# Three moves at the attentions' edges: gate products, centred values, early expert inputs

### What does this kernel compute?

```python
# layer 2, attention: input and forget gates from query, key and value side by side (key = value = context)
gate_in = jnp.concatenate((q, k, v), axis=-1)
ig = gate_in @ igate_kernel + igate_bias
fg = gate_in @ fgate_kernel + fgate_bias

# layer 3, attention: retention with 16 heads of 8 features, no softmax
v = jnp.einsum('bld,hde->bhle', value, W_V)
sim = jnp.einsum('bhnd,bhsd->bhns', q, k) * _decay_mask(L, H)[None]
ret = jnp.einsum('bhns,bhsd->bhnd', sim, v)
mu = ret.mean(axis=-1, keepdims=True)          # over the 8 features of a head
var = ret.var(axis=-1, keepdims=True)
ret = (ret - mu) / jnp.sqrt(var + GN_EPS)
gate = jax.nn.silu(query @ g_w.T + g_b)
out = ret * gate @ out_w.T + out_b

# layer 3, feed-forward: four layers of four dense experts
xhat = layernorm(x)
xe = xhat[None] * g[:, None, None, :] + b[:, None, None, :]
h = gelu(xe @ w1 + b1)                          # 128 -> 512
y = h @ w2 + b2                                 # 512 -> 128
```

### Which lines change?

Three edits. The gates' products with the context (CT) are put ahead of the wait for XT, and the loop over products is now outside the loop over the two batches. In the last attention the values are centred per head right after they are made (step `vc`), and the three steps that centred the result (`rn0` to `rn2`) are gone. The inputs of the first two experts are made in a step of their own (`xe0`) ahead of `hq` of the other half; the first two hidden products follow the transposition at once, and `lg`, and `hg` of the other half, come after them. The rest of ORDER is as before.

```diff
@@ ORDER, last attention and first experts, cut to the words around the changes @@
-... att3.0: gate ffn2.1: u8 u9 ...
+... att3.0: gate vc ffn2.1: u8 u9 ...
-... ret7 tok3 rn0 rn1 rn2 rn3 rn4 rn5 rn6 rn7 ...        (both halves)
+... ret7 tok3 rn3 rn4 rn5 rn6 rn7 ...
-... att3.1: hx k att3.0: p5 p6 att3.1: hq v hg moe0.0: head lg wt h00 h01
-h02 h03 h10 h11 xe2 h12 att3.1: gate off0 diag0 diag1 off1 diag2 moe0.0: h13 ...
+... att3.1: hx k att3.0: p5 p6 moe0.0: xe0 att3.1: hq v moe0.0: head h00 h01 lg att3.1: hg
+moe0.0: wt h02 h03 h10 h11 xe2 h12 att3.1: gate vc off0 diag0 diag1 off1 diag2 moe0.0: h13 ...
@@ TensorE @@
                 if name == "att2" and part == "hg":
-                    pe.wait_ge(act_drained, at["a", "xt"].drained)
                     gw = sm("mgw").rearrange("p (k m) -> p k m", k=3)
                     b_ = bank(at["d", "gates"])
-                    for b in range(NB):
-
-                        for k, rhs in enumerate((CT, CT, XT)):
+
+                    for k, rhs in enumerate((CT, CT, XT)):
+                        if k == 2:
+                            pe.wait_ge(act_drained, at["a", "xt"].drained)
+                        for b in range(NB):
                             last = mm(b_[0:64, 0:S], gw[:, (k + 1) % 3, MH * (1 - b):MH * (1 - b) + 64],
                                       rhs[:, hf, b * S:(b + 1) * S], start=(b == 0 and k == 0), stop=(b == NB - 1 and k == 2))
...
+                    if k == 0:
+                        pe.wait_ge(v_centred, hf + 1)
                     pe.wait_ge(dve_drained, at["d", "diag", 2 * k + 1].drained)
@@ VectorE @@
-                if stage == 0:
-                    last = dve.tensor_reduce(mu, ret, AX, ALU.add)
-                elif stage == 1:
-                    last = dve.tensor_scalar(flat_mu, flat_mu, 1.0 / HD, None, ALU.mult)
-                elif stage == 2:
-                    last = dve.tensor_tensor(ret, ret, bc(mu, [P, T, H, HD], 3), ALU.subtract)
-                elif stage == 3:
+                if stage == 3:
                     last = dve.tensor_tensor(retsq, ret, ret, ALU.mult)
...
+                if name == "att3" and part == "vc":
+
+                    v_ = V3[hf].rearrange("p t (h e) -> p t h e", h=H)
+                    m_ = mean_v.rearrange("p (t h) -> p t h", t=T)
+                    dve.wait_ge(act_drained, at["a", "v"].drained)
+                    settle(dve.tensor_reduce(m_, v_, AX, ALU.add))
+                    settle(dve.tensor_scalar(mean_v, mean_v, 1.0 / HD, None, ALU.mult))
+                    dve.tensor_tensor(v_, v_, bc(m_, [P, T, H, HD], 3), ALU.subtract).then_inc(v_centred, 1)
...
-                if name[:3] == "moe" and part == "head":
+                if (part == "head" and name[:3] == "moe" and (name, hf) != ("moe0", 0)) or part == "xe0":
                     dve.wait_ge(act_drained, at["a", "xh"].drained)
                     expert_input(0)
                     expert_input(1)
```

More of the change, by code:

```diff
@@ L67 @@
 att0.0: head body1 body2 tail att0.1: body2 ffn0.0: head body1 att0.1: tail ffn0.1: head ffn0.0: body2 ffn0.1: body1
[L68 to L101, removed]
+ffn0.0: tail att1.0: scores ffn0.1: body2 att1.0: body1 body2 tail ffn1.0: hx ffn0.1: tail att1.1: x0 ffn1.0: hl t0
@@ new lines @@
+t1 att1.1: x1 x2 x3 s0 x4 ffn1.0: u0 t2 u1 y0 att1.1: s1 x5 s2 x6 s3 x7 s4 x8 ffn1.0: u2 y1 u3 y2 u4 att1.1: s5 x9
+s6 x10 s7 x11 s8 x12 s9 x13 s10 x14 s11 x15 ffn1.0: y3 u5 att1.1: s12 s13 s14 ffn1.0: y4 u6 att1.1: s15 scores
+ffn1.0: y5 y6 att1.1: soft v0 v1 v2 v3 v4 ffn1.0: last n0 att1.1: v5 ffn1.0: n1 att1.1: v6 v7 v8 v9 v10 v11 v12 v13
+v14 v15 ffn1.0: n2 n3 att1.1: body2 tail att2.0: hx hg flog g0 g1 g3 ffn1.1: hx att2.0: g4 ffn1.1: hl t0 t1 t2 u0 u1
+att2.0: g5 ffn1.1: y0 u2 att2.0: em ffn1.1: y1 u3 att2.0: cols rows0 ffn1.1: y2 u4 y3 u5 att2.0: rows1 sc0g0 ffn1.1:
@@ new lines @@
+y4 u6 att2.0: sc1g0 rows2 ffn1.1: y5 y6 last n0 n1 n2 att2.0: val0g0 rows3 val1g0 sc0g1 sc1g1 ffn1.1: n3 att2.0:
+out0 mv0 val0g1 val1g1 out1 mv1 m0 m1 m2 att2.1: hx hg flog g0 g1 att2.0: m3 att2.1: g3 att2.0: m4 att2.1: g4 g5 em
+cols rows0 rows1 att2.0: m5 n0 n1 n2 n3 ffn2.0: hx att2.1: sc0g0 sc1g0 rows2 val0g0 ffn2.0: hl t0 t1 att2.1: rows3
+val1g0 sc0g1 sc1g1 out0 mv0 val0g1 val1g1 ffn2.0: u0 t2 att2.1: out1 mv1 m0 ffn2.0: u1 u2 u3 t3 att2.1: m1 ffn2.0:
+y0 att2.1: m2 m3 ffn2.0: u4 u5 att2.1: m4 ffn2.0: y1 u6 u7 att2.1: m5 ffn2.0: y2 att2.1: n0 n1 n2 ffn2.0: u8 att2.1:
@@ new lines @@
+n3 ffn2.0: u9 y3 u10 ffn2.1: hx ffn2.0: u11 y4 u12 ffn2.1: hl t0 ffn2.0: u13 y5 att3.0: k ffn2.0: u14 u15 y6 ffn2.1:
+t1 ffn2.0: y7 last n0 n1 n2 ffn2.1: u0 t2 ffn2.0: n3 ffn2.1: u1 u2 u3 t3 att3.0: hx ffn2.1: y0 u4 att3.0: hq v hg
+ffn2.1: u5 y1 u6 u7 y2 att3.0: gate vc ffn2.1: u8 u9 att3.0: off0 diag0 diag1 ffn2.1: y3 att3.0: off1 diag2 ffn2.1:
+u10 att3.0: diag3 ret0 off2 diag4 diag5 ret1 ffn2.1: u11 att3.0: tok0 off3 diag6 diag7 ret2 ffn2.1: y4 att3.0: off4
+diag8 diag9 ret3 ffn2.1: u12 u13 att3.0: tok1 off5 diag10 diag11 ret4 ffn2.1: y5 u14 att3.0: off6 diag12 diag13 ret5
@@ new lines @@
+ffn2.1: u15 att3.0: tok2 off7 diag14 diag15 ffn2.1: y6 att3.0: ret6 ret7 tok3 rn3 rn4 rn5 rn6 rn7 ffn2.1: y7 last n0
+n1 att3.0: px ffn2.1: n2 att3.0: pl p0 ffn2.1: n3 att3.0: p1 p2 p3 p4 att3.1: hx k att3.0: p5 p6 moe0.0: xe0 att3.1:
+hq v moe0.0: head h00 h01 lg att3.1: hg moe0.0: wt h02 h03 h10 h11 xe2 h12 att3.1: gate vc off0 diag0 diag1 off1
+diag2 moe0.0: h13 zc xe3 y0 h20 h21 att3.1: diag3 moe0.0: h22 att3.1: ret0 off2 diag4 diag5 moe0.0: h23 y1 h30
+att3.1: ret1 moe0.0: h31 h32 h33 att3.1: tok0 off3 diag6 diag7 ret2 moe0.0: y2 bias att3.1: off4 diag8 diag9 ret3
@@ new lines @@
+tok1 off5 diag10 diag11 ret4 off6 diag12 moe0.0: y3 last att3.1: diag13 ret5 tok2 off7 diag14 diag15 ret6 moe0.0:
+tail att3.1: ret7 tok3 rn3 rn4 rn5 rn6 rn7 moe1.0: head lg att3.1: px pl p0 p1 p2 p3 p4 moe1.0: wt h00 h01 h02 h03
+h10 h11 att3.1: p5 moe1.0: h12 att3.1: p6 moe1.0: h13 moe0.1: head lg moe1.0: bias y0 y1 moe0.1: wt moe1.0: xe2
+moe0.1: h00 h01 h02 h03 h10 h11 moe1.0: xe3 moe0.1: xe2 h12 h13 zc xe3 y0 h20 h21 h22 h23 y1 h30 h31 h32 h33 y2 bias
+y3 moe1.0: h20 h21 moe0.1: last tail moe1.0: h22 h23 h30 h31 moe1.1: head lg moe1.0: h32 moe1.1: wt moe1.0: h33 y2
@@ new lines @@
+y3 last moe1.1: h00 h01 moe1.0: tail moe1.1: h02 h03 h10 h11 xe2 h12 h13 bias xe3 y0 moe2.0: head moe1.1: h20
+moe2.0: lg moe1.1: h21 h22 h23 moe2.0: wt moe1.1: y1 h30 h31 h32 h33 y2 y3 last moe2.0: h00 h01 moe1.1: tail moe2.0:
+h02 h03 h10 h11 xe2 h12 h13 bias xe3 y0 moe2.1: head moe2.0: h20 moe2.1: lg moe2.0: h21 h22 h23 moe2.1: wt moe2.0:
+y1 h30 h31 h32 h33 y2 y3 last moe2.1: h00 h01 moe2.0: tail moe2.1: h02 h03 h10 h11 xe2 h12 h13 bias xe3 y0 moe3.0:
+head moe2.1: h20 moe3.0: lg moe2.1: h21 h22 h23 moe3.0: wt moe2.1: y1 h30 h31 h32 h33 y2 y3 last moe3.0: h00 h01
@@ L102 @@
+moe2.1: tail moe3.0: h02 h03 h10 h11 xe2 h12 h13 bias xe3 y0 moe3.1: head moe3.0: h20 moe3.1: lg moe3.0: h21 h22 h23
+moe3.1: wt moe3.0: y1 h30 h31 h32 h33 y2 y3 last moe3.1: h00 h01 h02 h03 h10 h11 xe2 h12 h13 bias xe3 y0 h20 h21 h22
+h23 y1 h30 h31 h32 h33 y2 y3 last
 """
@@ L451, in build @@
         off3 = [spare(1024 + 512 * s, 4, P) for s in range(2)]
-        mu3, v3, r3 = (spare(3072 + 64 * s, T * H) for s in range(3))
+        mu3, v3, r3, mean_v = (spare(3072 + 64 * s, T * H) for s in range(4))
         b2all = W[:, 3072:3072 + L3 * E3 * D].rearrange("p (l e d) -> p l e d", l=L3, e=E3)
@@ L500, in build @@
         y3_ready = sem("y3_ready")
+        v_centred = sem("v_centred")
         comb_ready = sem("comb_ready")
@@ L1952, in _ @@
                     settle(last)
-                if name[:3] == "moe" and part[:2] == "xe":
+                if name[:3] == "moe" and part in ("xe2", "xe3"):
                     expert_input(int(part[2]))
```

### What did one profiled run look like?

One profiled execution on the slowest core, in us unless ns is written; L12 is line 12 of the kernel. 1 busy time (PEld: TensorE's weight loads), 2 busy tenths in 40 slices (PEclk: granted clock), 3 DMA queues, 4 the chain that ended last, 5 costly groups with the idle time before them and its releaser, 6 DMA issues.

```text
span 755.8 us, 11941 instructions
## 1 busy us (share of the span) xinstructions
PE 657.6 (87%) x4626; PEld 461.7 (61%) x4626; DVE 473.8 (63%) x1362; ACT 291.7 (39%) x532; POOL 132.0 (17%) x145
## 2 busy tenths in 40 slices
PE   4589999899775798489999985797699999999997
PEld 2477767575643465355656663466477667767766
DVE  5357778418689656646686668635893585574632
ACT  1257767434032165233222321542442344343341
POOL 4300001005042100101000001400251043141510
PEclk9659999899978889889999997799699999999999
DMA  4630004130000000400011002200000300200000
GB/s 131 159 89 2 1 2 157 56 167 1 0 1 0 1 0 1 166 1 1 1 42 43 2 1 82 58 2 1 0 2 1 111 1 1 112 1 1 2 15 14
DMA packets 12008, 27.07 MB, mean 36 GB/s; under 512 B 816, under 2 KB 10288, under 8 KB 10800
## 3 DMA queue, kind: packets, MB, share of 16 engines
q1 hardware_dynamic: 11808, 26.17, 10.7%
q10 hardware_dynamic: 144, 0.13, 0.1%
HBM read 19.38 MB, written 0.52 MB: 26 GB/s over the span
## 4 chain that ended last, share of the span: by engine, by line
PE 74%; DVE 17%; ACT 3%; issue 2%; POOL 1%; DMA 1%; SPq 1%; DVEq 0%; ACTq 0%
PE bank L878 74%; DVE V L1336 3%; POOL RS L607 1%; DVE arena L1823 1%; DVE arena L1917 1%; DVE st L1329 1%; DVE W_scratch L1960 1%; DMA er<-W_scratch 1%; DVE base L1978 1%; ACT hidden L715 1%; ACT XT L715 1%; DMA X<-x_dram 0%; DVE X L1424 0%; SPq L527 0%; DVE XN L1637 0%
## 5 line engine op out<-in xcount | busy, mean ns | idle before, releaser
L715 ACT ACTIVATE hidden<-bank,small 128x512 f32<-128x512 f32 x154 | 105.6, 687 | 126.7 <-PE bank L878 126.6
L878 PE MATMUL bank<-arena 128*128 128x512 f32 (+1 forms) x288 | 123.9, 572 | 4.6 <-issue 2.7
L878 PEld LDWEIGHTS bank<-arena,hidden 128*128 128x128 f32 x1024 | 117.9, 192 | 10.4 <-issue 9.3
L878 PE MATMUL bank<-arena,hidden 128*128 128x128 f32 x1024 | 118.5, 275 | 0.0
L607 POOL TENSOR_TENSOR RS<-VE,mhalf 128x4 f32<-128x4 f32 (+1 forms) x20 | 24.0, 1199 | 512.8 <-DVE VE L1633 261.1
L878 PE MATMUL bank<-XT,W_scratch 128*128 128x512 f32 x200 | 99.6, 636 | 0.0
L1960 DVE SCALAR_TENSOR_TENSOR W_scratch<-bank,comb,W_scratch 128x128 f32<-128x128 f32 x128 | 36.0, 343 | 78.1 <-PE bank L878 77.8
L878 PEld LDWEIGHTS bank<-arena 128*128 128x128 f32 (+1 forms) x288 | 50.4, 187 | 56.2 <-issue 50.6
L878 PEld LDWEIGHTS bank<-W_scratch,hidden 128*128 128x128 f32 x560 | 66.6, 192 | 19.1 <-issue 11.8
L878 PE MATMUL bank<-W_scratch,hidden 128*128 128x128 f32 x560 | 69.3, 277 | 5.7 <-DVE hidden L1808 2.8
L878 PEld LDWEIGHTS bank<-XT,W_scratch 128*128 128x128 f32 x200 | 37.9, 204 | 37.9 <-issue 33.2
(11 more groups left out here) (242 smaller groups left out, 982.4 us busy)
## 6 DMA issues: line engine op xcount, KB each, us to landing
arena<-w_dram SPq DMA_DIRECT2D x4, 2048.0 KB, 7.7
W_scratch<-w_dram SPq DMA_DIRECT2D x1, 3072.0 KB, 10.2
q<-hidden SPq DMA_DIRECT2D x12, 128.0 KB
W_scratch<-w_dram SPq DMA_DIRECT2D x1, 1536.0 KB, 6.7
k<-W_scratch SPq DMA_DIRECT2D x12, 128.0 KB
q<-W_scratch SPq DMA_DIRECT2D x12, 128.0 KB
W_scratch<-w_dram SPq DMA_DIRECT2D x1, 1344.0 KB, 9.5
small<-small_dram SPq DMA_DIRECT2D x1, 1319.5 KB, 15.5
```

Of the source, the lines that this page charges most:

```text
L715: act.activation(dst, src, func, **kw).then_inc(act_drained, 1)
L878: return pe.matmul(dst, lhsT, rhs, start=start, stop=stop, is_transpose=turn or None, skip_group_check=True)
```

### What were the times without the change?

| | kernel before |
|---|---|
| median of 3 runs | 758.73 us |
| profiled execution, its own time | 757.63 us |
| its span in the trace | 755.8 us |
| mean granted TensorE clock | 0.923 |
| TensorE matmul busy | 657.6 us (87%) |
| VectorE busy | 473.8 us (63%) |
| ScalarE busy | 291.7 us (39%) |
| chain that ended last | TensorE 74%, VectorE 17%, ScalarE 3% |

### What was predicted before the run?

TensorE was taken to set the pace almost everywhere, the change acting at three places where it stands still. Gates 0.65 + centring 3.34 + experts 2.4 - delay 0.4 = 6.0 us, 758.7 to 752.7 us, range 749 to 757.

### Did it help?

| | before | after |
|---|---|---|
| median, 6 runs each | 758.09 us | 751.30 us |
| lowest to highest | 755.66 to 761.65 us | 747.22 to 752.42 us |
| profiled execution, its own time | 757.63 us | 749.63 us |
| its span | 755.8 us | 747.8 us |
| mean granted TensorE clock | 0.923 | 0.929 |

What follows compares the result with a forecast made beforehand.

Steps and rivals of the forecast that it cites:

- The three removed steps: Last attention, centring of the result: 1.67 us on the path to the projection with TensorE idle, 3.34 us in both halves.
- Their replacements on VectorE: Centring the values, about 1.6 us per half: hidden in the second, may delay TensorE's buffers 0 to 1 us in the first, say 0.4.
- Gates: Third attention: context products fill TensorE's 0.69 us wait for XT in the second half, about 0.65 us; nothing in the first.
- Expert inputs: Start of the experts: inputs made first let TensorE begin near 472.7, not 477.76 us; 2.4 us stay after later logits, table loads.
- The fourth hidden product: Start of the experts: began at 483.40 us before, put at about 481, the basis for the 2.4 us gain.
- Nothing in the sum for TensorE's clock: Whole kernel: the sum 0.65 + 3.34 + 2.4 - 0.4 has no term for a change in TensorE's granted clock.

### Why the prediction held, and where its steps did not

The forecast was 752.7 us, 0.8% less, between 749 and 757 us; measured were 751.3 us, ratio 0.9894 (0.9868 to 0.9921). The main cause is the centring: values centred when made instead of results centred at the end took 3.36 us (1.69 and 1.67 in the two halves) off a path on which TensorE waited, and with it alone the kernel ran at 0.9952 of before. The second is the start of the experts: its stretch, from the transposition of the expert input to the first per-head product of the other half, shrank by 3.5 us beside the centring, of which this edit brought 1.55 us when it stood alone and the rest came with TensorE's clock. The third is the gates, 0.75 us of wait. Timed one by one the three edits gave 0.9952, 0.9982 and 0.9959. That their product, 0.9893, meets the measured ratio is in part chance: each is known only to a quarter of a per cent, and with the centring and the experts' edit but without the gates' the kernel already ran at 0.9910.

- *The three removed steps count fully, 3.34 us, as TensorE was idle while they ran.* The size is right: 1.69 and 1.67 us less from the first step of the norm to the transposition behind it. The reading is not: in the first half TensorE ran 16 other products from 449.29 to 451.34 us, all through the three steps. Its wait came behind them, for VectorE's last step ahead of the transposition, and shrank from 4.71 to 3.02 us.
- *Their replacements on VectorE may delay TensorE, 0.4 us.* Too careful: in the first half the 516 products around them took 61.24 us before and after, and in every kernel tried. The second half's stretch around them took 43.03 us before and 43.02 after.
- *Gates, 0.65 us in the second half and nothing in the first.* Right for the wait: in the second half 11.86 us became 11.11, and in the first VectorE took the gates' rows 4.72 us after the input's transposition began, before and after. The step left out the clock behind it: the next stretch took 11.3 to 11.6 us in seven executions without this edit, and 9.1, 9.1 and 11.7 us in three with it. With the edit alone the kernel ran at 0.9959, in the second half alone at 0.9974; the full change without it ran at 0.9910 where the full change ran at 0.9894. The intervals overlap. It is open how much of the 2.3 us the full change gets on average.
- *Expert inputs ready five microseconds sooner, of which 2.4 us stay, with one pair of table loads more on ScalarE.* This is the step that failed, in its reason and in its size. The load did not come, one went: the tanh of the router ran with the table that the GELUs had loaded, 0.12 us ahead of the next GELU, where before 1.28 us of loading stood between them. And the readiness of the inputs alone was not what held the stretch from the expert input's transposition to the other half's first per-head product: with the inputs early and the order unchanged it took 16.5 us instead of 16.3, as TensorE filled its three banks and then waited 2.11 us for a GELU that stood behind the router's tanh. With the order changed and the inputs late it took 18.65 us. Only both together shorten it, to 14.8 us alone and to 12.8 us (12.6 in a second kernel) beside the centring, so 3.5 us instead of 2.4. The fourth hidden product, put at about 481 us, began near 476.3 (an estimate: two products of 0.43 us behind 475.46), 8.4 us after the transposition instead of 12.7, so 4.3 us sooner, and not all of that reached the end of the stretch. With the load between tanh and GELU taken away from the kernel before, 0.94 us went. The Trainium skill (ScalarE: Activation LUTs, section Table sets: the hidden batching unit) says that functions are loaded as named sets and advises to batch calls by set; this trace agrees, as tanh and GELU shared one load of 1.28 us once a GELU came first.
- *Nothing in the sum for TensorE's clock.* That was missing. In the profiled execution 0.3 and 0.6 us were lost by it, in the stretch behind the gates and in the projections behind the first half's norm, and 2.0 us won at the start of the experts, where TensorE was back at 2.4 GHz (granted 1.00) from 474 us on after all edits, and stayed at 1.2 GHz (granted 0.50) from 476 to 482 us with the start of the experts alone. The Trainium skill (TensorE: Matmul & The Clock Gate, section What's actually happening) names those two levels and ties the choice to how busy the array has been; these rows agree on the levels, but with the start of the experts alone the lower one stayed from 476 to 482 us although TensorE was busy for all 6.00 us of them.

So the stretches add up to 0.75 us of the gates, 3.36 us of the centring and 1.55 us of the experts' order and table, 5.7 us, and about 1.0 us of clock on balance: 6.7 us, where the timed runs gave 6.8 and the forecast 6.0. It was near because the centring, over half of it, was sized right, and for the rest by luck: the experts' 2.4 us were too much for what the edit gives alone and too little for what it gives with the clock.

### What carries over to other kernels?

A linear step can be moved to where its engine is idle: a mean taken off the result of a product can be taken off one of its factors instead. Here that was the same work on VectorE (475.6 us busy for 473.8), and done ahead of time it cost TensorE nothing. When an engine waits for an input, ask before moving the input what the consumer of the result waits for in its own order; here ScalarE's order, with a tanh ahead of the GELUs, held the stretch, and moving the input alone brought nothing, while both moves together did. Compare such edits by stretches between fixed marks, since spans of single executions differed by over 5 us before the first edited instruction.

### What did the runs show of the hardware?

- The order of two functions on ScalarE decides about a table load: with the tanh first the table was loaded at 472.00 us and again, for 1.28 us, between it and the GELU (481.37); with two GELUs first the tanh and the GELU behind it needed no load.
- A granted clock of 0.50 lasted from 476 to 482 us although TensorE was busy for all 6.00 us of them; in another kernel with the same instructions in this stretch it had ended by 474 us, 6 us after the stretch began. Putting the centring beside the new start of the experts moved such phases by enough to gain 2.0 us in one place and to lose 0.6 in another (one execution each, and once more with the gates as before).
